# Cross-attention and mixture-of-experts block: reordering VectorE's and ScalarE's work in the output projection

### What does this kernel compute?

```python
x = x + xattn(layernorm(x), ctx)            # ends with: out @ Wo + bo + lora(out)
xf = layernorm(x).reshape(N, d)
scores = softmax(xf @ w_gate)               # 8 experts
weights, idx = top_k(scores, 2)
pos = (cumsum(one_hot(idx)) * one_hot(idx)).sum(-1) - 1   # rank of a token at its expert
exp_x[expert, pos] += xf[token]             # rows gathered by expert
h = silu(exp_x @ c_fc[:, :F]) * (exp_x @ c_fc[:, F:])
out = x + sum(weights * (h @ c_proj))
```

### What was edited?

In VectorE's program `choose(b-2)` no longer stands behind `low(b+1, 0)`: it opens the iteration. Both `low` of batch b+1 move behind `residual(2b)` and `place(b-2)`, ahead of `residual(2b+1)`, and `weights_low(b-2)` goes to the end of the iteration, behind `norm(b)`. In ScalarE's program `turned_copy(b-1)` goes ahead of `high(b+1)`. No operation is added, removed or resized; TensorE's, GpSimd's and the DMA queue's programs are the same.

```diff
@@ scalar @@
             for b in range(B):
+                if b >= 1:
+                    turned_copy(b - 1)
                 if b + 1 < B:
                     high(b + 1)
-                if b >= 1:
-                    turned_copy(b - 1)
                 if b >= 2:
                     weights_high(b - 2)
                 deviations(b)
@@ vector @@
             for b in range(B - 1):
-                low(b + 1, 0)
                 if b >= 2:
                     choose(b - 2)
-                low(b + 1, 1)
                 residual(b * QT)
                 if b >= 2:
                     place(b - 2)
-                    weights_low(b - 2)
+                for q in range(QT):
+                    low(b + 1, q)
                 residual(b * QT + 1)
                 norm(b)
+                if b >= 2:
+                    weights_low(b - 2)
             choose(B - 3)
             residual(NT - 2)
             norm(B - 1)
```

### What does the profiler show before the change?

The page is one execution under the profiler, slowest core; times in us unless marked ns, Lnnn a source line. Parts: engine busy times, 40 slices in busy tenths (PEclk is TensorE's granted clock), DMA queues, the critical chain, the costliest instruction groups (busy, mean ns, idle before and its releaser), DMA issues. The chain is left out here.

```text
span 1826.6 us, 29874 instructions
## 1 busy us (share of the span) xinstructions
PE 1652.2 (90%) x11237; PEld 1473.5 (81%) x11238; DVE 1024.5 (56%) x2318; ACT 789.6 (43%) x1802; POOL 652.4 (36%) x772
## 2 busy tenths in 40 slices
PE   6899999999999999999999997877598999999970
PEld 3798998989999989999989996666477888888760
DVE  6577777677677677677687668455411121211115
ACT  4465565656566656556556565221111221221210
POOL 4123233232233232323332322343446633635406
PEclk7899999999999999999999998888799999999995
DMA  6031031040040040130130032744533313313129
GB/s 239 1 87 46 6 101 32 7 125 15 13 118 9 24 110 6 38 102 9 40 91 9 17 94 73 233 131 130 197 133 138 127 51 144 137 42 142 35 69 293
DMA packets 121081, 155.96 MB, mean 85 GB/s; under 512 B 8480, under 2 KB 89776, under 8 KB 120928
## 3 DMA queue, kind: packets, MB, share of 16 engines
q1 hardware_dynamic: 109440, 110.89, 20.1%
q0 software_dynamic: 10944, 43.05, 6.7%
q10 hardware_dynamic: 576, 0.40, 0.1%
HBM read 93.50 MB, written 60.82 MB: 84 GB/s over the span
## 5 line engine op out<-in xcount | busy, mean ns | idle before, releaser
L1650 PE MATMUL ps_h<-w,x_slotsT 128*128 128x512 f32 x1152 | 279.0, 401 | 9.1 <-POOL w L1539 7.5
L1053 POOL TENSOR_TENSOR prob<-ipa_exp,rsum 112x8 f32<-112x8 f32 x128 | 25.8, 202 | 726.5 <-DVE rsum L1252 726.5
L1219 DVE TENSOR_TENSOR pT_l<-ps_ring,pT_h 125x448 fp32r<-125x448 f32 x384 | 237.9, 620 | 64.5 <-ACT pT_h L1106 63.9
L1650 PEld LDWEIGHTS ps_h<-w,x_slotsT 128*128 128x128 f32 x1152 | 218.0, 192 | 58.1 <-issue 8.4
L1362 PE MATMUL ps_ring<-ident,prob 112*125 112x112 f32 x1536 | 230.0, 273 | 2.1 <-DVE pT_l L1219 1.0
L1057 POOL TENSOR_SCALAR prob<-prob,rsum 112x746 f32<-112x746 f32 x256 | 227.5, 901 | 0.0
L1138 ACT ACTIVATE prob<-ps_s,nmax 112x746 f32<-112x746 f32 x256 | 226.2, 886 | 0.0
L1362 PEld LDWEIGHTS ps_ring<-ident,prob 112*125 112x125 f32 x1536 | 209.2, 190 | 6.2 <-issue 3.2
L1106 ACT CAST pT_h<-ps_ring 125x448 fp32r<-125x448 f32 x384 | 207.1, 540 | 10.3 <-PE ps_ring L1362 1.9
L1340 PE MATMUL ps_ring<-ctxT_h,weights 128*128 128x376 f32 x768 | 205.5, 348 | 1.3 <-DVE ctxT_l L1201 1.3
L1380 PE MATMUL ps_ring<-pT_h,V 125*128 125x224 f32 x768 | 182.2, 282 | 27.0 <-DVE pT_l L1219 25.9
(11 more groups left out here) (206 smaller groups left out, 3067.3 us busy)
## 6 DMA issues: line engine op xcount, KB each, us to landing
stage<-in_L_ffn_c_fc POOLq DMA_DIRECT2D x6, 3072.0 KB, 11.3
slots_scratch<-zero SPq DMA_DIRECT2D x5, 3584.0 KB, 14.7
slots_scratch<-zero SPq DMA_DIRECT2D x3, 3840.0 KB, 15.9
stage<-in_L_ffn_c_proj POOLq DMA_DIRECT2D x6, 1536.0 KB, 7.6
x_slots<-slots_scratch SPq DMA_DIRECT2D x34, 256.0 KB, 2.6
slots_scratch<-y SPq DMA_DIRECT2D x32, 256.0 KB, 2.1
oT_scratch<-oT SPq DMA_DIRECT2D x64, 112.0 KB, 2.3
weights<-oT_scratch SPq DMA_DIRECT2D x8, 896.0 KB, 6.7
```

The costliest lines, as they stand in the source:

```text
L1219: last = nc.vector.tensor_tensor(pT[1][at], ps[0:KC, 0:4 * TQ].rearrange("p (c n) -> p c n", c=4), pT[0][at].bitcast(F32), ALU.subtract)
L1650: mm = nc.tensor.matmul(ps_h[:, j], xT[:, a, c], W1[buf][:, m, c, j * 512:(j + 1) * 512], start=(n == 0), stop=(n == 3 * XC - 1))
```

### How long did it take before?

| what | value |
|---|---|
| median of 3 runs | 1832.6 us (1827.64 to 1834.66) |
| profiled execution: time, span | 1828.23 us, 1826.6 us |
| PE busy, whole span | 1652.2 us (90%) |
| DVE, ACT, POOL busy, whole span | 1024.5, 789.6, 652.4 us |
| mean granted TensorE clock | 0.951 |
| projection stage | about 1145 to 1317 us |
| PE busy from 1150.00 to 1317.30 | 123.82 of 167.30 us |
| DVE, ACT, POOL busy there | 89.72, 32.65, 62.09 us |

### What happened to the run time?

Change in run time: -1.8%.

The changed kernel takes 1797.0 us (median of 4 runs, 1795.76 to 1799.4); the kernel before took 1830.5 us (median of 4 runs, 1827.64 to 1834.66). The ratio is 0.9821 (95% interval 0.9807 to 0.9836). The profiled execution has a span of 1794.1 us, 32.5 us less than the 1826.6 us of before.

What follows compares the result with a forecast made beforehand. TensorE was taken to be held in the projection by rank matmuls waiting on a choice stuck behind the next batch's load. Gains of 30 and 3.5 us, minus 3, about 31 us off, gave 1802 us, between 1795 and 1812.

Steps and rivals of the forecast that it cites:

- The cause: Projection: TensorE's rank matmuls wait 4.96 us for VectorE's choice, behind the next batch's low part, ScalarE and a load.
- The size: Four stalled batches, to tile 14's product: 85.8 us becomes 56, 30 us less, some 20 stalls, the rest slower TensorE stretches.
- The first gate: Projection, first gate: it waited 3.34 us; ScalarE's new order frees it, adding about 3.5 us to the gain.
- The allowance against the gain: VectorE's work of 12 to 13 us nears the new period; stalls up to 1 us a batch may remain: minus 3.
- The sum: Whole kernel: 30 us from four batches, about 3.5 from the first gate, minus 3, about 31 us off.
- The way to the other side: Loads issued every 14 instead of 21 us collide with scatters and stores; period stays at 21 us or above, 1835 us.

### Why was the prediction right?

**The cause: right, and one move is all of it.** The prediction said that TensorE's rank matmuls waited for the choice of experts, and that the choice waited in VectorE's program behind a low part of the next batch whose load had not landed. The stretch to look at is the one from the product of tile 6 to that of tile 14, four batches of two tiles. In the kernel before it took 85.8 us, with the whole change 55.3 us. With the choice alone moved ahead of the low parts it took 55.4 us, and the whole kernel 1800.9 us against 1832.5 us of the kernel before beside it. With the choice back behind the first low part (and ScalarE's order back with it, which by itself left the stretch at 55.4 us) and the other moves kept, it took 83.7 us, and the kernel 1828.9 us. With the load halved and the old order, each of the four waits fell by 0.5 to 2.7 us as the load's own time fell by 1.2 to 3.0 us. The Trainium skill's page "PSUM — Partial Sum Buffer", section "Engine vs sequencer instructions", says that the queues of ScalarE and VectorE are strictly first in, first out; the trace agrees: VectorE had nothing to do from 1215.7 to 1219.86 us, the logits had been ready since about 1213.9, and it did not begin the choice, at 1220.86, until the low part ahead of it was done.

**The size: 30 us forecast for tiles 6 to 14, 30.5 measured.** The prediction took 14.0 us for a batch without a stall, read from the old trace behind the last stall, and 55.34 / 4 = 13.8 came out. TensorE's slower running behind each stall, which it counted in, was needed: idle time alone was 20.4 us, 4.96 to 5.39 us in each of the four batches. The other 10.1 us are the same 306 matmuls at a mean granted clock of 0.84 instead of 1.00.

The busy times around one stall of the kernel before show where that comes from: the beginning and the end of the stall, the first 4 us behind it, and what came next (stretch, length, busy us of PE, PEld, DVE, ACT and POOL, granted clock, DMA share, GB/s).

```profile
1198.40:1200.40 2.00, 0.00 (x0) 0.00 (x0) 1.75 (x8) 0.99 (x2) 0.00 (x0) 1.00 0.57 201
1201.40:1203.40 2.00, 0.03 (x1) 0.03 (x1) 1.93 (x6) 0.00 (x0) 1.61 (x2) 0.50 0.00 0
1203.40:1207.40 4.00, 4.00 (x17) 3.51 (x18) 2.98 (x9) 2.03 (x3) 0.49 (x1) 0.50 0.00 0
1208.40:1212.40 4.00, 4.00 (x21) 3.03 (x19) 1.20 (x1) 0.00 (x0) 3.39 (x3) 1.00 0.42 128
```

TensorE sat idle for 5 us. Its granted clock was still 1.00 (2.4 GHz) at the beginning of the stall and 0.50 (1.2 GHz) at its end, and TensorE then worked without a break at 0.50 from 1203.40 to 1207.40 before it ran at 1.00 again from 1208.40. The Trainium skill's page "TensorE: Matmul & The Clock Gate", section "Part 1: The HAM clock gate", says that the clock is halved when TensorE has been idle and given back after sustained activity; the trace agrees, with 0.50 at the end of the stall and 1.00 from 1208.40. In this case the clock cost half as much again as the idle time.

**The first gate: right in kind, size not borne out.** The prediction put 3.5 us on freeing the first gate, the first product for the experts' scores, by ScalarE's new order. The gate came 3.7 us earlier (1170.58 against 1174.24), but the next product then had to wait 2.37 us for its low part, because its load landed only at about 1172.5. It ran 8.50 us instead of 7.32 behind that, at a lower clock: 0.66 from 1174.60 to 1183.10, against 0.77 from 1177.22 to 1184.54 before. At tile 6 the gain was 1.5 us. The term counted the wait removed, not the load that stood right behind it. How much of the 1.5 us is the order's own stays open: in five profiled executions with ScalarE's old order the gate waited 2.9 to 5.3 us each time, but the way from the first product to tile 6 took 45.9 to 48.8 us, against 45.2 us in the one with the new order; and with ScalarE's order alone put back the kernel took 0.9827 of the time before, which can't be told from 0.9821.

**The allowance against the gain: not needed.** The prediction took off 3 us for stalls of up to 1 us a batch, since it put VectorE's work at 12 to 13 us a batch and the weights' low part now stands ahead of the next choice. VectorE was busy for 46.15 / 4 = 11.5 us in a period of 13.8 us, and there was no stall, but it was near. The timeline of VectorE in the changed kernel, at the end of a choice:

```profile
1224.05 0.16 DVE L690 TENSOR_TENSOR ahead<-both 112x8 f32<-112x8 f32 x1
1224.59 0.69 DVE L648 TENSOR_TENSOR x_ring<-ps_proj,x_ring 112x512 f32<-112x512 f32 x1 [0.38 <-PE ps_proj L779]
```

The choice ended at 1224.21 and the rank matmuls began at 1224.39 with no wait, 0.2 us later. With the choice alone moved, where the weights' low part stays ahead of the second residual, the choice for the same batch ended at 1225.50 and its rank matmuls began at 1227.18, 1.7 us later. So the other moves in VectorE's program used up slack and gave nothing in this stretch once the choice stood first (55.3 against 55.4 us).

**The sum: nearly right, in part by luck.** The sum was 30 + 3.5 - 3 = 30.5 us, written as about 31, and it was 30.5 + 1.5 + 0.5 = 32.5 us in the profiled executions, the last 0.5 us in the experts. The gate's 2.0 us too much and the 3 us needlessly taken off cancel in part, which is luck. Of the 5 us between the forecast 1802 and the measured 1797.0 us, about 2 are the kernel before itself, whose median was 1832.6 us at the forecast and 1830.5 us with one run more; the rest is a gain of 33.5 us in the medians against the 31 forecast.

**The way to the other side did not come.** The prediction's strongest case against itself was that the loads, issued more often, would collide with scatters and stores and hold the period at 21 us. Loads, stores and scatters are now issued every 13.8 instead of 21.5 us, and the DMA share of the stretch rose from 0.42 to 0.58. The loads did not pile up: in that stretch their median time from issue to landing was 5.9 us against 6.9 before, and ScalarE, which copies the turned rows first, never waited for one from batch 3 on. The scatters did take longer, 6.9 and 7.0 us by the medians of their two groups against 3.6 and 3.0, but no engine waited for them. With the choice alone moved, where that wait can still be seen, it was 15.7 us in four, against 18.6 before.

### What carries over to other kernels?

Where an engine that works in program order serves two chains, look at which instruction stands ahead of the one that the bottleneck waits for, and whether it waits for a DMA. Older work whose inputs are there goes first; work that waits for a load goes as late as its consumer allows. Follow the releaser back through the other engines' waits before costing the fix. Price a stall of TensorE with the slower busy stretch behind it, read from the granted clock, and take a stage's floor from one repetition that ran without a stall. Of several moves made together, one may give nearly all: here one line in VectorE's program was worth 31.6 us (1800.9 against 1832.5 us), and the whole change 33.5 us (1797.0 against 1830.5 us); the two ratios, 0.9825 and 0.9821, can't be told apart.

### What did the runs show of the hardware that was not expected?

In the kernel before, the choice itself was slow in all four stalled batches: it took 3.2 to 3.7 us, and 1.8 us in the changed kernel. It ran beside GpSimd's bias add there, since the load that held the choice and the load that the add waits for are issued 1.1 us apart behind the end of a second product (1212.43 and 1213.56). The add is two instructions, the second begun at 1222.6, and ran from 1221.34 to 1223.82:

```profile
1221.34 2.48 POOL L566 TENSOR_TENSOR x_ring<-x_ring,bo_sb 112x512 f32<-112x512 f32 x2 [8.46 <-DMA x_ring<-in_x]
```

```profile
1221.75 0.88 DVE L681 CAST idxf<-idx 112x4 f32<-112x4 uint32 x1
1222.66 1.27 DVE L683 TENSOR_TENSOR hot<-iota_e,idxf 112x16 f32<-112x16 f32 x2
```

The same two lines take 0.17 and 0.26 us in the changed kernel (1209.35 and 1209.56), where the choice has moved away from the add. The cast ended with the first of the two adds and the compares with the second. At this batch that is 1.7 us of the chain that held TensorE for 4.96 us. The Trainium skill's page "SBUF — State Buffer", section "SBUF: two separate sides", says that VectorE and GpSimd share a port pair: a GpSimd operation, or a VectorE instruction of a two-port mode or with two inputs in SBUF, whichever starts first, holds the pair for its whole instruction, and the other waits; the trace agrees, as the cast ended at 1222.63 and the second add began at 1222.6. In the changed kernel the add meets the low parts instead: the one at 1213.41 took 4.26 us, and the low parts beside it, at 1213.32, took 3.20 us instead of 2.09, where VectorE had slack. That the port is the cause is read from the overlap alone; no run separated the two.
